# Writing the negated row maxima straight behind the fourth maximum, ahead of statistics and rotation

**Profiler page.** How to read it: one execution, slowest core, us unless ns; L and a number is a source line. 1 busy time by engine, 2 the same in 40 slices (tenths; PEclk the granted TensorE clock), 3 DMA queues, 4 the chain that set the end, 5 groups by cost and what they waited for, 6 DMA issues and landing times.

```text
span 2076.6 us, 31813 instructions
## 1 busy us (share of the span) xinstructions
PE 1262.5 (61%) x10584; PEld 893.0 (43%) x10585; DVE 1019.2 (49%) x2671; ACT 668.3 (32%) x1035; POOL 789.7 (38%) x989
## 2 busy tenths in 40 slices
PE   2396588845940522997852358888833335987761
PEld 1395466635840200886721124444421114976620
DVE  6444677772479300333451658777677001323432
ACT  2142376712410100442310137666610002533310
POOL 0624055514233766005547022222006763044364
PEclk9997699956965755998965659888956656998885
DMA  8232044202310111444411000000001212444321
GB/s 314 78 91 72 28 166 167 89 7 78 86 34 19 47 67 48 123 146 128 128 55 48 3 12 2 1 0 0 1 1 41 69 47 74 151 133 125 112 60 41
DMA packets 100090, 150.12 MB, mean 72 GB/s; under 512 B 21520, under 2 KB 54928, under 8 KB 99216
## 3 DMA queue, kind: packets, MB, share of 16 engines
q1 hardware_dynamic: 58768, 75.30, 11.2%
q0 software_dynamic: 20480, 41.98, 7.0%
q10 hardware_dynamic: 20736, 31.47, 4.5%
HBM read 74.16 MB, written 74.45 MB: 72 GB/s over the span
## 4 chain that ended last, share of the span: by engine, by line
PE 35%; DVE 19%; issue 16%; another core or an unknown queue 16%; ACT 4%; POOL 3%; DMA 2%; SPq 2%; ACTq 1%; DVEq 0%; POOLq 0%
PE PS L908 6%; PE PS L930 4%; PE PS L845 3%; PE PS L300 2%; PE PS L298 2%; PE PS L299 2%; PE PS L1789 2%; DVE AREA L1961 2%; PE PS L916 2%; POOL AREA L1098 2%; POOL slots_top L624 2%; DVE XN L407 2%; PE PS L893 2%; PE PS L1764 1%
## 5 line engine op out<-in xcount | busy, mean ns | idle before, releaser
L1098 POOL DMA_INDIRECT AREA<-results_top,ROW x320 | 304.1, 950 | 524.5 <-DMA results_top<-AREA 338.5
L624 POOL DMA_INDIRECT slots_top<-XN,ROW x320 | 317.3, 992 | 358.3 <-DVE ROW L578 225.1
L740 DVE SCALAR_TENSOR_TENSOR AREA<-PS,AREA 128x512 f32<-128x512 f32 x64 | 43.8, 690 | 348.0 <-issue 218.7
L908 PE MATMUL PS<-WGU,AREA 128*128 x768 | 189.1, 391 | 1.8 <-ACT AREA L972 1.8
L1961 DVE TENSOR_REDUCE AREA<-PS 128x4 f32<-128x1024 f32 x128 | 156.8, 1225 | 40.5 <-PE PS L1764 38.6
L1009 DVE SCALAR_TENSOR_TENSOR AREA<-PS,AREA 128x512 f32<-128x512 f32 x96 | 66.4, 691 | 220.2 <-ACT AREA L983 167.2
L1881 ACT ACTIVATE AREA<-PS,AREA 128x1024 f32<-128x1024 f32 x128 | 142.8, 1115 | 92.9 <-PE PS L1776 90.9
L710 ACT ACTIVATE AREA<-PS 128x512 f32<-128x512 f32 x64 | 38.1, 597 | 400.0 <-remote 276.8
L908 PEld LDWEIGHTS PS<-WGU,AREA 128*128 128x128 f32 x768 | 144.1, 198 | 19.5 <-ACT AREA L972 2.7
L930 PE MATMUL PS<-WD,AREA 128*128 x768 | 114.1, 296 | 57.6 <-DVE AREA L1004 56.3
L930 PEld LDWEIGHTS PS<-WD,AREA 128*128 128x128 f32 x768 | 107.6, 207 | 71.4 <-DVE AREA L1004 52.9
(11 more groups left out here) (257 smaller groups left out, 3239.3 us busy)
## 6 DMA issues: line engine op xcount, KB each, us to landing
AREA<-slots_top SPq DMA_DIRECT2D x96, 256.0 KB
results_top<-AREA ACTq DMA_DIRECT2D x96, 256.0 KB
slots_top<-ZERO SPq DMA_DIRECT2D x24, 512.0 KB, 3.3
AREA<-slots_top SPq DMA_DIRECT2D x48, 128.0 KB
results_top<-AREA ACTq DMA_DIRECT2D x48, 128.0 KB
AREA<-query_rows SPq DMA_DIRECT2D x48, 128.0 KB, 2.9
slots_top<-XN,ROW POOLq DMA_INDIRECT x320
AREA<-results_top,ROW POOLq DMA_INDIRECT x320
```

The lines of the kernel that those rows point to most:

```text
L624: nc.gpsimd.indirect_dma_start(out=L.xs[q], out_offset=bass.IndirectOffsetOnAxis(ap=ROW[:, n:n + 1], axis=0), in_=XN[:, t * D:(t + 1) * D] ...
L908: ins = nc.tensor.matmul(o, XTF[:, v, j * P:(j + 1) * P], w, start=True, stop=True)
L1098: nc.gpsimd.indirect_dma_start(out=slots[L.tag][u][:, c * D:(c + 1) * D], out_offset=None, in_=L.ys[g * GT // L.tiles], in_offset=bass.Ind ...
```

**Old kernel.**

| what | us |
| --- | --- |
| time, median of 3 (lowest, highest) | 2072.2 (2069.74, 2076.15) |
| time of the profiled execution | 2078.51 |
| span of the profiled execution | 2076.6 |
| busy in the span: TensorE, VectorE, ScalarE, GpSimd | 1262.5, 1019.2, 668.3, 789.7 |
| maxima L1961, 128 of them: busy | 156.8 |
| 1250 to 1490 us, inside the second attention: TensorE, VectorE, ScalarE busy of 240 | 210.62, 186.95, 160.31 |
| granted TensorE clock in that stretch | 0.90 |

**Reference program.**

```python
# x: (16, 256, 128) normed; H = 16 heads of 8, 4 key/value heads, no mask
q, k, v = x @ Wq, x @ Wk, x @ Wv
q, k = rope(q), rope(k)                      # rotation
scores = einsum('bhqd,bhkd->bhqk', q, k) / sqrt(128)
p = softmax(scores)
o = einsum('bhqk,bhkd->bhqd', p, v)
x = x + o @ Wo
```

**Change tried.** In each turn, the write of the negated maxima moves from ahead of the first maximum to behind the fourth of the turn before, so it stands ahead of that turn's statistics and rotation. It now waits for the maximum that was issued just before it. Its arguments are the same, shifted by one turn; the same 32 writes are made, and no other engine's program changes.

```diff
             def turn(i, c):
                 t = i * 8 + c
-                if tile_exists(i, c + 1):
-                    wait(dve, b_max, 4 * t + 8)
-                    wait(dve, b_q1tr, t + 2)
-                    nc.vector.tensor_scalar(QP[(c + 1) % 4][:, :, 24], MX[:, (c + 1) % 2, :], -1.0 / MSCALE, None,
-                                            ALU.mult).then_inc(b_m.sem, 1)
                 for g in range(4):
                     if tile_exists(i, c + 2):
                         wait(dve, b_s, 4 * t + g + 9)
                         nc.vector.reduce_max(by_group(MX[:, c % 2, :], g),
                                              PS[:, 2:4, :].rearrange("p b (r k) -> p b r k", k=256), axis=AX.X
                                              ).then_inc(b_max.sem, 1)
+                    if g == 3 and tile_exists(i, c + 2):
+                        wait(dve, b_max, 4 * t + 12)
+                        wait(dve, b_q1tr, t + 3)
+                        nc.vector.tensor_scalar(QP[(c + 2) % 4][:, :, 24], MX[:, c % 2, :], -1.0 / MSCALE, None,
+                                                ALU.mult).then_inc(b_m.sem, 1)
                     if g == 0 and tile_exists(i, c + 1):
                         wait(dve, b_q2tr, t + 2)
                         wait(dve, b_st, 4 * t)
```

**Forecast.** The prediction took a loop through VectorE to bound the second attention's turns. 0.12 us over some 30 turns gave 3.6 us, or 5 us with 0.05 us for a second wait; it forecast 2076 us, range 2069 to 2081.

**Effect.** The kernel needs nearly the same time, 0.5% more.

The changed kernel took 2086.84 us (median of 33 runs, 2070.41 to 2103.93), the kernel before 2076.15 us (33 runs, 2062.99 to 2087.28) in the same comparison. The ratio is 1.005, 95% interval 1.003 to 1.007: 0.5% slower, 10.7 us by the medians. The three times of before known ahead of the prediction (median 2072.2) lay low in that spread.

What follows compares the result with a forecast made beforehand.

Steps and rivals of the forecast that it cites:

- TensorE's saved wait is not kept: Ahead of TensorE's transposes, 0.31 us of waiting a turn goes, but none is kept, as later scores want the first maximum.
- The strongest way to a gain: If TensorE's transposes and second product bind, not the maximum, up to 0.31 us a turn, 9 us, is saved: 2063 us.
- The way grows by 0.12 us a turn: On VectorE, the write waits for the fourth maximum's end; the rotation moves 0.20 us later, the next first maximum 0.12 us.
- a second wait in front of the write: On VectorE, a possible extra 0.05 us a turn at the moved write, raising the loss from 3.6 to 5 us.
- The write's old cost of 0.08 us: Ahead of the first maximum on VectorE, the write cost the loop 0.08 us, subtracted from the rotation's 0.20 us delay.
- the 0.08 us at which a maximum follows a write: On VectorE behind the moved write, the statistics were taken to follow it by 0.08 us.
- One us of way is one us of time: In the second attention, 0.12 us a turn over some 30 turns was priced directly as 3.6 us of time.
- A loss of over 0.3%: Whole kernel slower by over 0.3%: chance 0.25, beside 0.65 for within 0.3% and 0.10 for faster by over 0.3%.

**Why the prediction was wrong.**

**The main cause.** The second attention runs in a loop over VectorE: fourth maximum, statistics, rotation, next first maximum, then TensorE's next scores. The moved write has to wait for the end of the maximum ahead of it, and that made the way from the start of the fourth maximum to that of the next first one longer in every turn: 2.42 us in place of 2.24 in most turns, in both traces of the changed kernel. The kernel lost 10.7 us in 33 runs (ratio 1.005, interval 1.003 to 1.007). In the traces the second attention, from TensorE's first transpose of packed keys to its last output product, takes 317.8 us twice, where two traces of before have 308.5 and 307.9: 9.6 us more. Of these, 5.1 us are the 31 ways added up (73.9 us, with 68.7 and 69.0 before), and 4.5 us are work whose length follows TensorE's clock: 1.9 us in the parts of the turns from first to fourth maximum, which take 5.99 us at full clock in both kernels, and 2.6 us behind the last maximum. Whenever the way was made longer in another manner, the kernel grew slower: with an idle write of the same kind added to the kernel before, a way of 2.50 us and 18.7 us lost; with a second write ahead of the moved one, for which that one waits, 2.66 us and 21.7 us lost.

**"TensorE's saved wait is not kept": right.** The forecast was that taking away TensorE's wait of 0.31 us ahead of the transposes gains nothing, as the scores behind them want the first maximum. In the stretch of 240 us in the middle of the attention TensorE's 9.8 us of waiting ahead of the transposes vanished, and 10.6 us came back: for the maxima 12.7 us in place of 6.9, for the rotation 3.5 in place of none, for ScalarE 4.8 in place of 3.5. The wait for the rotation had not been seen: the next transpose (L1840) writes to the bank that the rotation reads, so the program has it wait for the rotation. TensorE now reaches it sooner, and the rotation comes later. The strongest way to a gain, 2063 us if the transposes and not the maximum bind, did not happen.

**"The way grows by 0.12 us a turn": right in kind, too small.** The forecast was 0.12 us, all of it for the write's wait for the end of the fourth maximum, or 0.17 if a second wait in front of the write cost something. It grew by 0.18. The wait cost what was forecast: the first instruction behind the fourth maximum starts 1.26 us after its start and not 1.14. The statistics then followed 0.11 us behind the write, not 0.08, and from the start of the statistics to that of the rotation's last instruction it took 0.80 us where it had taken 0.77. The write's old cost of 0.08 us ahead of the first maximum is gone. So 0.12 + 0.11 + 0.03 - 0.08 = 0.18. The forecast had used the 0.08 us at which a maximum follows a write for an instruction of another kind. That is the term that was mis-sized, by 0.06 us a turn, an estimated 1.8 us over 30 turns. Even so the direct cost came out near the forecast: 5.1 us for all ways together, where 3.6 to 5 had been added up, as some of the ways grew by less than 0.18 us or not at all.

The Trainium skill, in the page VectorE: DVE Perf Modes, section The DRAIN you can't avoid, says of eight chained copies, timed with a semaphore after each and with one after the last alone, that the semaphore "costs nothing extra here". The traces of this kernel don't bear that out for a maximum of 128x1024: the write that waits for its end starts 1.26 us after the maximum's start, the statistics that don't wait 1.14 us after it, 0.12 us earlier.

**"One us of way is one us of time": the step that failed.** The forecast multiplied the longer way of a turn by 30 turns and put what the longer turn does to TensorE's clock at nothing. But TensorE's granted clock falls to its low level again and again in the second attention, and a turn's part from first to fourth maximum then takes 7.1 to 7.5 us as a rule in place of 5.99. With longer ways more time was spent at the low level: 99.4 us of the attention in both traces of the changed kernel, with 91.3 and 89.4 before, 95.4 to 99.3 in three kernels with a way of 2.29 us (the write between statistics and rotation, with TensorE's transposes early or held back, and the statistics moved ahead of the fourth maximum), and 116.3 and 117.1 with the idle write and with two writes. The work behind the last maximum, the same in all, shows what that costs: 22.9 us with 3.4 us at the low level, 25.8 with 11.2 and 27.0 with 14.3. So the attention grew by 1.7 to 2.5 times the ways in all seven kernels with a longer way: by 9.6 us for 5.1 us of ways in the changed kernel, 4.7 to 5.5 for some 2 us in the three kernels with a way of 2.29 us, 19.7 for 8.8 with the idle write, 23.9 for 12.2 with two writes.

Whole runs say the same more roughly. Runs of the kernel before that spent a us more at the low level took 0.26 and 0.34 us longer on the two chips. The kernel with two writes spent 31 us more there in the mean of its runs: about 10 us of time, with the 12 us of the ways 22 of the 21.7 measured. For the changed kernel 9 us more (standard error 5) are 2 to 3 us, with the 5.1 us of the ways 7 to 8 of 10.7; what is missing lies within the interval (0.3% is 6 us, 0.7% is 15 us).

**Early transposes are not the cause.** Holding them back behind the rotation left the changed kernel as slow (0.43%, 0.10 to 0.77, beside 0.47%, 0.21 to 0.73), and the attention took 317.2 us in place of 317.8. With the write between statistics and rotation, early transposes gave 0.44% (0.14 to 0.74) and an attention of 313.2 us, late ones 0.38% (0.12 to 0.63) and 313.7. The idle write, with the moved write back at its old place and transposes that wait for it as before, lost 0.85%.

**What stays open.** Why a longer way brings more time at the low level was not shown. Nor do whole runs tell a small step from a larger one: three kernels whose way was 2.29 us, 0.05 us over before, lost 5.0 to 8.3 us, and their intervals overlap that of the changed one. That they lost only half as much in the attention rests on one trace of each. No kernel with the early write and a way equal to before's was run.

**The range.** It was centred on three runs of before with a median of 2072.2 us; 33 gave 2076.15. The forecast added 4 us and stopped at 9 over that low start, so it left room for neither the clock nor the start. The start alone doesn't explain the miss: 10.7 us over 2072.2 are 2082.9, above the range too. A loss of over 0.3% had been given a chance of 0.25.

**What to carry to other kernels.**

Before an instruction is moved directly behind the one whose result it reads, look at what its old neighbours hid: here 0.12 us of waiting for an end appeared on the loop, while the write had been nearly free (0.08 us) at the end of the queue. If the loop passes through that engine, a consumer that is served earlier gains nothing and the delay is paid in each turn. Where TensorE's granted clock already falls within such a loop, don't price a longer turn at full clock alone; take the range wide enough for about twice the direct sum.

**What the runs showed of the hardware.**

- Waits and a short instruction in a row: behind a write of 128x16 that had waited for the maximum's end, a rotation with three waits in front of it started after 0.19 us, statistics with one wait after 0.11 us, and a write that waits for the write ahead of it after 0.23 us. The three waits alone don't make the 0.19: where the statistics stood between the maximum and the write, so that the write had nothing left to wait for, the same rotation started 0.11 us behind it.
- The clock fell although TensorE was never idle for long: from 1250 to 1490 us its longest wait was 0.8 us, in both kernels, with mean clocks of 0.85 to 0.87 from the first to the last maximum of the second attention.
- The pattern of the falls repeats: in the two traces of the changed kernel, from two runs, the parts from first to fourth maximum agree to 0.01 us in every turn (7.42 and 7.41, 7.37 and 7.36 among them), and so does the whole stretch from first to last maximum (284.27 and 284.28). The two traces of before differ by 3.6 us in that stretch but by 0.6 in the whole attention (308.5 and 307.9), as the one with fewer falls in it has more behind it. A stretch that ends ahead of the pipeline's tail thus misleads about the cost of the clock.
